# First attention layer of a two-layer convolutional attention kernel: energies from rounded high and low parts on row halves, in groups of four blocks

**Profiler page.** One profiled execution on the slowest core, in us unless ns is written; L12 is line 12 of the kernel. 1 busy time (PEld: TensorE's weight loads), 2 busy tenths in 40 slices (PEclk: granted clock), 3 DMA queues, 4 the chain that ended last, 5 costly groups with the idle time before them and its releaser, 6 DMA issues.

```text
span 564.3 us, 8799 instructions; the slowest of 8 cores (562.7 to 564.3 us)
## 1 busy us (share of the span) xinstructions
PE 547.9 (97%) x3562; PEld 333.9 (59%) x3562; DVE 396.6 (70%) x539; ACT 379.0 (67%) x551; POOL 157.4 (28%) x88
## 2 busy tenths in 40 slices
PE   4999999999999999999989999999999999999997
PEld 3555333333333333333579777878888888888885
DVE  3778777777777777762887788977666878856434
ACT  4754937575757575778775364548788878885662
POOL 0963000101010101011676149656666500000000
PEclk9999999999999999999989999999999999999999
DMA  8400000000000000000000000000020004130300
GB/s 217 142 0 2 1 1 1 1 2 2 1 2 1 2 1 1 1 4 1 2 0 1 1 0 1 0 1 1 1 19 1 0 2 47 10 56 2 56 1 37
DMA packets 5882, 8.80 MB, mean 16 GB/s; under 512 B 2770, under 2 KB 3026, under 8 KB 5842
## 3 DMA queue, kind: packets, MB, share of 16 engines
q1 hardware_dynamic: 5842, 8.24, 7.0%
HBM read 6.10 MB, written 2.11 MB: 15 GB/s over the span
## 4 chain that ended last, share of the span: by engine, by line
PE 91%; DVE 5%; DMA 1%; issue 1%; ACT 0%; SPq 0%; DVEq 0%
PE ps L805 31%; PE ps L606 20%; PE ps L586 20%; PE ps L791 5%; PE ps L704 4%; PE ps L533 3%; PE ps L756 3%; DMA xs<-x_in 1%; PE ps L738 1%; DVE first_neg L1330 1%; PE ps L713 1%; PE ps L636 1%; DVE xs L1324 1%; PE ps L567 1%; PE ps L596 1%; DVE k0s L1202 1%
## 5 line engine op out<-in xcount | busy, mean ns | idle before, releaser
L586 PE MATMUL ps<-k0s,q0s 64*64 64x512 f32 x1024 | 131.6, 592 | 1.6 <-DVE k0s L1202 1.2
L1422 DVE TENSOR_TENSOR plo<-prob,phi 128x1024 fp32r<-128x1024 f32 x64 | 89.5, 1399 | 30.3 <-ACT prob L1071 28.3
L1062 ACT ACTIVATE phi<-ps 128x1024 fp32r<-128x1024 f32 x64 | 65.6, 1026 | 60.8 <-PE ps L791 59.1
L1336 DVE TENSOR_REDUCE unit_neg<-ps 128x1 f32<-128x1024 f32 x48 | 58.8, 1224 | 37.1 <-PE ps L704 36.8
L1176 POOL TENSOR_TENSOR att<-att,prob 128x1024 f32<-128x1024 f32 x30 | 74.0, 2467 | 38.5 <-DVE plo L1422 38.2
L586 PEld LDWEIGHTS ps<-k0s,q0s 64*64 64x64 f32 x1024 | 37.7, 133 | 72.0 <-issue 62.3
L805 PE MATMUL ps<-phi,v_high 128*128 128x512 f32 x256 | 69.8, 396 | 0.0
L805 PE MATMUL ps<-phi,v_low 128*128 128x512 f32 x256 | 69.3, 396 | 0.4 <-ACT phi L1062 0.4
L1071 ACT ACTIVATE prob<-ps 128x1024 f32<-128x1024 f32 x64 | 65.3, 1020 | 0.0
L1219 DVE TENSOR_SCALAR_CACHE_REDUCE ring_values<-ps 128x1024 f32<-128x1024 f32 x40 | 48.8, 1224 | 18.6 <-PE ps L586 18.3
L1219 DVE TENSOR_SCALAR_CACHE_REDUCE ring_halves<-ps 128x1024 f32<-128x1024 f32 x38 | 46.3, 1224 | 16.7 <-PE ps L586 16.5
(11 more groups left out here) (146 smaller groups left out, 826.8 us busy)
## 6 DMA issues: line engine op xcount, KB each, us to landing
xs<-x_in SPq DMA_DIRECT2D x8, 512.0 KB, 11.0
y_out<-xs SPq DMA_DIRECT2D x8, 256.0 KB, 6.1
att<-z_dram SPq DMA_DIRECT2D x4, 256.0 KB, 5.5
att<-w_parts SPq DMA_DIRECT2D x1, 384.0 KB, 12.6
att<-w_parts SPq DMA_DIRECT2D x1, 256.0 KB, 4.8
wo0s<-w_o SPq DMA_DIRECT2D x1, 128.0 KB, 12.3
ident<-identity SPq DMA_DIRECT2D x1, 64.0 KB, 8.0
z_dram<-rzg SPq DMA_DIRECT2D x4, 2.0 KB
```

The costliest lines, as they stand in the source:

```text
L586: last = mm(dst[h:h + D0, j, :], q0[half, t * P + h:t * P + h + D0], k0[half, cols(n)], start=True, stop=True)
L1062: nc.scalar.activation(phi[:, u % SLOTS, :].rearrange("p (k n) -> p k n", k=2), banks, ACT.Exp).then_inc(s1_hi, 1)
L1336: nc.vector.tensor_reduce(unit_neg[:, g // GROUP % 2, i, w:w + 1], ps[:, bank:bank + 2, :].rearrange("p k n -> p (k n)"), AX.X, ALU.max, n ...
L1422: nc.vector.tensor_tensor(plo[:, u % SLOTS, :], prob[:, u % SLOTS, :], phi[:, u % SLOTS, :].bitcast(F32), ALU.subtract).then_inc(s1_lo, 1)
```

**Old kernel.**

| what | value |
|---|---|
| median of 3 runs | 571.62 us (570.57 to 573.18) |
| the profiled execution, its own time | 566.07 us |
| its span, slowest core | 564.3 us |
| PE busy | 547.9 us (97% of the span) |
| DVE busy | 396.6 us (70%) |
| ACT busy | 379.0 us (67%) |
| energies of the first layer, matmuls (L586) | 131.6 us |
| attention of the first layer, matmuls (L606, all ring places) | 131.2 us |
| PE, share of the chain that ended last | 91% |
| first piece of that chain: second chunk of x lands | from 2.11 us, 8.27 us long |
| energies, first and last block | start at 14.68 us and 244.06 us |
| PE busy in the stretch 100 to 250 us | 150.0 of 150.0 us |
| DVE and ACT busy in that stretch | 109.0 us and 100.4 us |

**Task.**

```python
def _L0_conv_ref(x, Wq, bq, Wk, bk, Wv, bv, Wo, bo, gamma):     # x: 4 x 256 x 64 x 64, C4 = 64
    q = _conv1x1(x, Wq, bq).reshape(b, -1, hw)                   # hw = 4096
    k = _conv1x1(x, Wk, bk).reshape(b, -1, hw)
    v = _conv1x1(x, Wv, bv).reshape(b, -1, hw)
    energy = jnp.einsum('bcn,bcm->bnm', q, k)
    att = jax.nn.softmax(energy.reshape(b, hw * hw), axis=-1).reshape(b, hw, hw)
    out = jnp.einsum('bcm,bmn->bcn', v, att).reshape(b, -1, h, w)
    return gamma[0] * _conv1x1(out, Wo, bo) + x
...
def _L1_conv_ref(x, ...):        # the same with D = 32, values of 256 channels, softmax over each row
```

**Change tried.**

- Queries and keys of the first layer are kept as two fp32r parts, high (`q0_hi`, `ks`) and low (`q0_lo`, `k0_lo`). The energies of a block are three products, high by high, high by low and low by high, each of 64 rows by 128 columns of weights; the two row tiles of a block stand in the two row halves of the array (6 matmuls for each block, where 4 float32 ones were).
- ACT writes the high parts, DVE the low ones. For chunks after the first, two transfers in SBUF copy the high and the low keys to the other 64 partitions.
- PE issues four blocks of energies, then four of attention. Energies have three buffers of two banks, sums one pair of banks (0 and 1) where they had two; a chunk's first attention waits until the sums of the chunk before have been moved out.
- The ring has 23 places instead of 27, and the energies run up to 20 blocks and one group ahead. The folded biases are computed before the first attention.
- The load of chunk n of x waits until chunk n-2 has landed.

```diff
@@ -50,22 +50,38 @@
 IN_VALUES, IN_LOW, IN_HALF, IN_PROB, IN_WEIGHTS = range(5)
-VALUES_PLACES = 8
+VALUES_PLACES = 4
 LOW_PLACES = 6
 HALVES_PLACES = 2 * XBUF
 PLACES = ([(IN_VALUES, s) for s in range(VALUES_PLACES)] + [(IN_LOW, s) for s in range(LOW_PLACES)]
-          + [(IN_HALF, s) for s in range(6)] + [(IN_PROB, s) for s in range(SLOTS)]
+          + [(IN_HALF, s) for s in (1, 2, 3, 0, 4, 5)] + [(IN_PROB, s) for s in range(SLOTS)]
           + [(IN_HALF, s) for s in range(6, HALVES_PLACES)] + [(IN_WEIGHTS, 0)])
 RING = len(PLACES)
 E_AHEAD = RING - 3
-EBUF = 2
-FOLD_BANK = 3
-SUM_BANK = 6
+GROUP0 = 4
+BUFFERS = (4, 2, 6)
+RAMP = (2, 5, 8, 12)
+FOLD_BANK = 1
+SUM_BANK = 2
 def energies_before(i):
-    return min(U0 + 2 * max(i, 1), E_AHEAD + i, BLOCKS)
+    if i < 2 * GROUP0:
+        return U0 + RAMP[i // 2]
+    return min(E_AHEAD + GROUP0 * (i // GROUP0 + 1), BLOCKS)
+def energy_bank(i):
+    return BUFFERS[(i - U0) % len(BUFFERS)] if i >= U0 else 2 + 2 * (i % 2)
+def max_bank(n):
+    if n == 0:
+        return 0
+    return energy_bank((n + 1) * U0 + 2) if n < NC - 1 else 4
 def last_block(place):
...
@@ -221,11 +231,8 @@
         xs = sb("xs", [P, NC, CT, BANK], F32)
-        with nc.sbuf_tensor("q0s", [P, N], F32) as q0:
-            pass
         qs = sb("qs", [P, N], F32R)
-        with nc.sbuf_tensor("k0s", [P, N], F32) as k0:
-            pass
+        q0_hi, q0_lo = qs[:, 0:N // 2], qs[:, N // 2:N]
         ks = sb("ks", [P, N], F32R)
         prob = sb("prob", [P, SLOTS, WIDE], F32)
@@ -304,9 +311,10 @@
         v0 = v0s[:, 0:NT * D0].rearrange("p (t m) -> p t m", t=NT)
         ring_low = v0s[:, NT * D0:2 * N].rearrange("p (s n) -> p s n", s=LOW_PLACES)
-        with nc.sbuf_tensor("ring_values", [P, VALUES_PLACES, WIDE], F32) as ring_values:
+        with nc.sbuf_tensor("ring_values", [P, 2 * VALUES_PLACES, WIDE], F32) as ring_values:
             pass
         v_high = sb("v_high", [P, NT * C], F32R)
+        k0_lo = v_high[:, 0:N]
         v1_halves = [v[:, :].rearrange("p (t h c) -> p t h c", t=NT // 2, h=2) for v in (v_low, v_high)]
         def v1(t, count=1):
...
@@ -333,12 +341,11 @@
         ps = ctx.enter_context(nc.psum_tensor("ps", [P, 8, BANK], F32))
         def energy_banks(i):
-            first = (4 if i >= U0 else 2) + 2 * (i % EBUF)
-            return ps[:, first:first + 2, :]
+            return ps[:, energy_bank(i):energy_bank(i) + 2, :]
         def sum_bank(n, r):
-            return 2 * (n % 2) + r
+            return r if n < NC - 1 else 6 + r
         x_loaded = [sem(f"x_loaded{n}") for n in range(NC)]
         w0_loaded = sem("w0_loaded")
...
@@ -473,11 +487,20 @@
             sp.dma_start(w0raw, weights[:, 0:W0]).then_inc(w0_loaded, 16)
             sp.dma_start(pc[:], percol).then_inc(pc_loaded, 16)
             for n in range(1, NC):
+                if n >= 2:
+                    sp.wait_ge(x_loaded[n - 2], 16)
                 sp.dma_start(xs[:, n, :, :], x[:, n, :, :]).then_inc(x_loaded[n], 16)
                 if n == 1:
                     sp.dma_start(ident[:], ident_d).then_inc(ident_loaded, 16)
             sp.dma_start(w1raw, weights[:, W0:W0 + W1]).then_inc(w1_loaded, 16)
             sp.dma_start(wo0s[:], wo0).then_inc(wo_loaded, 16)
+            for n in range(1, NC):
+                sp.wait_ge(p0_khi, n + 1)
+                sp.dma_start(ks[D0:P, cols(n)].bitcast(F32), ks[0:D0, cols(n)].bitcast(F32)).then_inc(k_doubled[n], 16)
+                sp.wait_ge(p0_k, n + 1)
+                sp.dma_start(k0_lo[D0:P, cols(n)].bitcast(F32), k0_lo[0:D0, cols(n)].bitcast(F32)).then_inc(k_doubled[n], 16)
             sp.wait_ge(consts_set, 1)
...
@@ -573,31 +597,43 @@
                 n, u = divmod(i, U0)
                 if i < U0 and i % 2 == 0:
-                    pe.wait_ge(p0_q, i // 2 + 1)
+                    pe.wait_ge(p0_qlo, i + 2)
                     pe.wait_ge(p0_k, 1)
-                if i >= EBUF:
-                    pe.wait_ge(s0_evac, max(i - EBUF + 1, U0 if i >= U0 else 0))
+                if u == 0 and n >= 1:
+                    pe.wait_ge(k_doubled[n], 32)
+                if i >= U0:
+                    pe.wait_ge(s0_evac, max(i - len(BUFFERS) + 1, U0))
+                elif i >= 2:
+                    pe.wait_ge(s0_evac, i - 1)
+                if i >= 2 * U0 and i % U0 == 5:
+                    pe.wait_ge(neg_set, i // U0)
                 dst = energy_banks(i)
-                for j in range(2):
-                    t = 2 * u + j
-                    half = slice(j * D0, (j + 1) * D0)
-                    for h in range(0, P, D0):
-                        last = mm(dst[h:h + D0, j, :], q0[half, t * P + h:t * P + h + D0], k0[half, cols(n)],
-                                  start=True, stop=True)
+                for q_part, k_part in ((q0_hi, ks), (q0_hi, k0_lo), (q0_lo, ks)):
+                    for j in range(2):
+                        half = slice(j * D0, (j + 1) * D0)
+                        last = mm(dst[:, j, :], q_part[half, u * P:(u + 1) * P], k_part[half, cols(n)],
+                                  start=k_part is ks and q_part is q0_hi, stop=q_part is q0_lo)
                 last.then_inc(s0_energy, 1)
             def turn_max(n):
                 pe.wait_ge(lanes_max, n + 1)
-                if n >= 2:
-                    pe.wait_ge(s0_out, n - 1)
-                mm(ps[:, sum_bank(n, 0), 0:P], lane_max[:, n:n + 1].to_broadcast([P, P]), ident[:],
+                if n >= 1:
+                    pe.wait_ge(s0_evac, min((n + 1) * U0 + 3, BLOCKS))
+                mm(ps[:, max_bank(n), 0:P], lane_max[:, n:n + 1].to_broadcast([P, P]), ident[:],
                    start=True, stop=True).then_inc(lanes_turned, 1)
             def attend0(i):
                 n, u = divmod(i, U0)
+                if u == 0 and n == NC - 1:
+                    pe.wait_ge(s0_evac, BLOCKS)
+                elif u == 0 and n >= 1:
+                    pe.wait_ge(s0_out, n)
                 pe.wait_ge(s0_exp, i + 1)
                 for j in range(2):
@@ -614,18 +650,21 @@
                 else:
                     pe.wait_ge(s0_both, n + 1)
                 pe.wait_ge(wo_loaded, 16)
-                if n in (3, 4):
+                if n == 3:
                     pe.wait_ge(s0_evac, BLOCKS)
-                elif n == 0:
+                elif n == 4:
+                    pe.wait_ge(neg_set, NC)
+                elif n == 5:
                     pe.wait_ge(s0_out, NC - 1)
                 elif n == 2:
                     pe.wait_ge(rsum_set, 1)
-                elif n in (5, 6, 1):
-                    pe.wait_ge(wo_moved, (5, 6, 1).index(n) + 1)
+                elif n in (6, 0, 1):
+                    pe.wait_ge(wo_moved, (6, 0, 1).index(n) + 1)
                 for k in range(CT):
                     if n == NC - 1:
                         last = mm(ps[:, WO_BANK[n] + k, :], wo0s[:, k * P:(k + 1) * P], att[:, cols(n)],
@@ -649,13 +688,8 @@
             pe.wait_ge(p0_k, NC - 1)
             turn_max(0)
             energy0(U0)
-            pe.wait_ge(p0_q, NC)
-            pe.wait_ge(p0_k, NC)
-            pe.wait_ge(p0_vout, NC - 1)
             energy0(U0 + 1)
             project0(TURN, NC - 1)
             def fold(index):
@@ -666,24 +700,29 @@
                               gbo[:, k:k + 1], start=k == 0, stop=k == CT - 1)
                 last.then_inc(folded, 1)
+            pe.wait_ge(consts_set, 2)
+            pe.wait_ge(w1_loaded, 16)
+            pe.wait_ge(p0_vhi, NC)
+            for index in range(len(FOLDS)):
+                fold(index)
+            issued = energies_before(0)
             for i in range(BLOCKS):
-                for ahead in range(energies_before(i), energies_before(i + 1)):
+                for ahead in range(issued, energies_before(i)):
+                    if ahead == U0 + 2:
+                        pe.wait_ge(p0_q, NC)
+                        pe.wait_ge(p0_k, NC)
+                        pe.wait_ge(p0_vout, NC)
                     energy0(ahead)
-                if i == VALUES_BY:
-                    pe.wait_ge(p0_vout, NC)
-                if i in FOLD_BEHIND:
-                    if i == FOLD_BEHIND[0]:
-                        pe.wait_ge(neg_set, 1)
-                        pe.wait_ge(consts_set, 2)
-                        pe.wait_ge(w1_loaded, 16)
-                    fold(FOLD_BEHIND.index(i))
-                turned = i + E_AHEAD - TURN_MAX_BEHIND
-                if turned < BLOCKS and turned % U0 == U0 - 1:
-                    turn_max(turned // U0)
-                if i == U0:
+                issued = energies_before(i)
+                if i % U0 == U0 - 1 and i < BLOCKS - U0 - 1:
+                    turn_max(i // U0 + 1)
+                elif i == BLOCKS - U0 - 3:
+                    turn_max(NC - 1)
+                if i == 0:
                     pe.wait_ge(fold_set, 2)
                 if i in WO_AT:
...
@@ -926,10 +968,13 @@
                     act.wait_ge(p0_qk, n + 1)
```

(84 more changed lines are left out.)

**Predicted.** PE was taken to bound the first layer, until DVE's 1.31 us per block takes over. Savings of 8 us (groups), 2 us (projections) and 2 us (second chunk) took 12 us off 571.6: 559.5 us, 8 times in 10 between 550 and 569.

**After the run.** Slower: a run takes 0.97% more time than it did.

The kernel became slower: 576.92 us median against 573.06 us for the kernel before, run beside it; the ratio is 1.0097 (95% interval 1.0072 to 1.0122), some 5.6 us. Forecast were 559.5 us, and 550 to 569. (The medians of the kernel before were 573.06, 569.67 and 566.95 us in the three sets of runs, so each kernel is compared by its ratio to the kernel before of its own set. The ratios are of undisturbed runs alone, while the medians are of all, whose difference here is 3.9 us.)

What follows compares the result with a forecast made beforehand.

Steps and rivals of the forecast that it cites:

- the steady groups: First layer, four blocks of energies and four of attention: 6.54 us instead of 6.88; 24 groups at 0.33 us give 8 us.
- the projections: Between the first layer's projections, where tilings already change: 14 blocks of the new energies give 2 us.
- an earlier second chunk of x: At the start: the second chunk of x, landing only at 10.4 us behind six others, should come earlier, worth 2 us.
- the single pair of sum banks: First layer's sums: one pair of banks costs little, as four blocks of energies (2.8 us) cover the moving out.
- the two row halves of the array run together: Energies on PE: six matmuls per block, two at a time, take 0.69 us where 0.86 us stood; four blocks save 0.67 us.
- the 630 us feared for halves that run one after the other: Strongest counter-case: energies cost 1.38 us per block, 0.5 us more over 112 blocks; kernel about 630 us; slower had chance 0.11.
- The wait of a group's fourth block of energies for one of the three buffers: Within each group of four: the fourth block waits about 0.1 us for the first one's evacuation.
- The two changes of tiling: Within each group, between energies and attention: at most 0.15 us each, 0.25 us for both.
- The chance of 0.11 for "slower": Whole kernel: slower 0.11, against 0.80 for faster by over 0.5% and 0.09 for within 0.5%.
- 1.31 us per block: DVE's evacuations in the first layer: 1.23 us and 0.08 for reading its accumulator, the limit once PE is shortened.

**Why the prediction was wrong.**

The forecast was 12 us faster, from 571.6 to 559.5 us; measured was 0.97% slower (interval 0.72 to 1.22), some 5.6 us. The sum was 8 us from the steady groups, 2 us from the projections, 2 us from an earlier second chunk of x, and nothing for the first layer's end. Two steps failed: the end had no term and cost about 6 us, and the 8 us of the steady groups were nothing, because two costs within a group were put too low.

**The main cause of the slowdown is the end of the first layer, which the forecast left out.** The last chunk's 16 exponentials on ScalarE can't start before PE has transposed the chunk's maxima (the maximum is "turned") and DVE has reduced them. They run one behind the other, 1.14 us each; the sum over all exponentials comes behind them, and only the attention that PE still has left hides them. In the kernel before, 19 blocks of attention and six output projections stood between the maximum and the sum, 25 pieces of 0.86 us or 21.5 us, and the exponentials took from 247.6 to 267.2 us, 19.6 us: it just fitted, and PE's matmul of the sum did not wait. In the new kernel the ring is four places shorter and the last energies come as a group of four, and the maximum is turned four blocks of attention later (ahead of block 109 instead of 105; ahead of 107 was possible with this ring too). Besides, the chunk before is moved out by ScalarE after the first of the 16 exponentials instead of the sixth, which costs it a wait of 2.05 us. That leaves 21 pieces, 18.0 us, for exponentials that took from 251.7 to 272.7 us, 21.0 us.

From attention 104 to the second layer it took 33.8 us instead of 27.8. Of the 6.0 us, PE stood still for 3.67 us ahead of the sum. Another 0.6 us was lost at the first exponentials: two blocks of attention took 2.30 us (255.59 to 257.89) instead of 1.72, and the third exponential, which the next attention needed, had ended only at 257.74 us. The last 1.6 us came behind the sum, where the same work took 6.40 instead of 4.77 us; the granted clock was 0.50 from 274 to 277 us there, and 1.00 in the kernel before. With the maximum turned ahead of block 107, the moving out after the sixth exponential, and all else new, the kernel ran at 1.0001 of the old time (0.9968 to 1.0034), and the end took 28.3 us; the old kernel with only these two places made late ran at 1.0106 (1.0037 to 1.0175). Neither is enough alone: with the maximum earlier the ratio was 1.0122, with the moving out later 1.0074. The forecast's sentence "the single pair of sum banks costs little: four blocks of energies cover the moving out" looked at PE alone, where the moving out was indeed covered in the chunks before the last; it missed that ScalarE works in order, so that a move-out placed early holds up the exponentials behind it, at the one place where they are the longest chain. One pair of banks did not even ask for that place there: the last chunk's sums have banks 6 and 7 to themselves, and the later move-out needed no other change of banks.

**The gain in the steady groups, 8 us, was zero.** That the two row halves of the array run together was right: pairs of matmuls started 0.23 us apart, as computed, so the 630 us feared for halves that run one after the other did not come. But a group of four blocks took 6.89 us, not 6.54 (the forecast's own terms make 6.56), and the eight old pieces had taken 6.87. Two terms were too small. The wait of a group's fourth block of energies for one of the three buffers was put at 0.1 us and measured 0.32 us: the first block's evacuation started 1.1 us after its first matmul and held the buffer 1.2 us more, and three blocks of energies are over in 2.2 us. The two changes of tiling were put at 0.25 us and measured 0.37 us in groups of four (0.11, 0.09 and 0.17 us) and 0.36 us in groups of two, where there was no wait for buffers and four blocks took 6.92 us. The 0.12 and 0.22 us make 8 us over 24 groups, all that was forecast. The number format alone doesn't explain the change's price: between the projections, where all products are fp32r and only the tiles differ, the first pair of energies took 0.34 us (30.36 to 30.70) and the last 0.33 us (31.62 to 31.95) instead of 0.23. The cross-check is the kernel with float32 energies in the new schedule: 6.87 us per group, and 1.0144 (1.0073 to 1.0214) of the old time. The Trainium skill, "TensorEngine Tiling (Array Packing)", section "Key Properties", says that a change of tiling mode drains the engine, while tiles of one mode work side by side; the traces agree with both as far as the times go (0.36 us for the two changes of a group, 0.23 us per pair).

**The start gave nothing either.** Between the projections a chunk took 4.98 us (from 27.44 to 32.42) instead of 5.26, which is the forecast 2 us over seven chunks. The earlier second chunk did not help: ScalarE could round it at 8.67 instead of 10.41 us, but the first energies started at 15.73 us, not 14.68, since they now wait 2.42 us for DVE, which writes low parts of queries and keys (2.5 us) where it wrote float32 keys (1.5 us). And ahead of the first attention stand the folded biases (12 small matmuls from 55.21) and a 0.78 us wait for DVE. The first attention started at 57.46 us, 1.6 us later than before, and 2.7 us later in the mean of the 8 cores. While the ring filled, six of eight cores had a granted clock of 0.89 to 0.94 between 50 and 80 us (0.72 on core 1 from 60 to 64), after these waits; the kernel before had 1.00 there. With the end repaired, the first attention still started 1.9 us and the second layer 1.1 us later than before in the mean of the cores. What of that the start is worth was not tried apart.

**What kept the range from holding the time**: the three gains came to 2 us of 12, and the end took 6 us that had no term. The chance of 0.11 for "slower" rested on the row halves alone; the way it came about was another.

What stays open: in the profiled execution, core 1 also took 5.7 us more over the second layer than the old kernel's core 3 (296.4 against 290.7 us), with a granted clock of 0.78 from 480 to 490 us; core 0 took 3.8 us more than in its own old run, the other six between 2.1 us less and 1.5 us more. On core 1 PE waited 1.15 and 1.29 us for ScalarE (483.94 and 485.95) just before and at the start of the slow stretch. The new energies are not needed for it: in the old kernel with the late end, core 5 had 0.83 in the same window, behind a wait of 1.27 us for ScalarE. No run isolates what makes ScalarE late there.

**What to carry to other kernels.**

Before a schedule is changed, find the chain that the next stage waits for (here: last energies, maximum, 16 exponentials, sum) and count how much work the engine that sets the pace has left to hide it; a look-ahead that is four places shorter costs nothing in the middle and may cost its whole length at the end, once that slack is used up. Here the order of two small steps gave the loss back, with the ring still four places shorter. An engine that works in order carries its waits into whatever stands behind: a move-out that is free for TensorE can still hold up ScalarE's chain. And a cheaper matmul of another tiling is worth its saving per block times the blocks of a group, less the two changes: 0.17 us times 4 against 0.37 us, which left 0.3 us for a wait on buffers to eat.

**What the runs showed of the hardware.**

- Evacuations of 1024 columns with a maximum, 1.22 us long, started 1.14 to 1.15 us apart when nothing held them up (96.65, 97.80); the 0.08 us for reading the accumulator is not on top. The forecast had 1.31 us per block.
- A change between 64x64 float32 and 64x128 fp32r tiles cost 0.18 us, half of 0.36 us; 0.17 us of a group's 0.37 us lay at the start and end of the attention, the rest at the energies. No run separates the price of the tiles from that of the number format in the attention.
- A wait of 3.5 to 3.7 us at the end of the first layer was followed by the lower clock on all 8 cores after, on 7 of 8 with the float32 energies, and on 6 of 8 in the old kernel with the late end (0.83 to 0.91 from 265 to 285 us); with waits of 0.3 us at the sum, and with one of 1.57 us between 258 and 263 us, the clock stayed at 1.00 in this stretch on all cores. It is not the only place of the lower clock: from 280 to 300 us the kernel before, without such a wait, had 0.91 on 3 of its 8 cores, and the new kernel with only the moving out later on 6. The Trainium skill, "TensorE: Matmul & The Clock Gate", section "What's actually happening", says that the full clock has to be earned by a busy array and falls back when it idles; the traces agree for the stretch from 265 to 285 us, with 1.00 where PE stayed busy.
